# Two attention layers on one core: mixed stages reordered with lags between the engines, and a sum bank opened by its first weigh matmul

### Which function is being tuned?

```python
def _L0_conv_ref(x, ...):                       # layer 0
    g_x, theta_x, phi_x = conv1x1(x, g_w, g_b), conv1x1(x, theta_w, theta_b), conv1x1(x, phi_w, phi_b)
    f_div_C = softmax(einsum('bcn,bcm->bnm', theta_x, phi_x), axis=-1)
    y = einsum('bnm,bcm->bcn', f_div_C, g_x)
    W_y = conv1x1(y, W_w, W_b)
    f_div_C1 = softmax(einsum('bcn,ck->bnk', phi_x, mb) * scale, axis=-1)
    W_y1 = conv1x1(einsum('bnk,ck->bcn', f_div_C1, mb), Wz1_w, Wz1_b)
    return W_y + x + W_y1

def _L1_conv_ref(x, weight):                    # layer 1
    g_x = transpose(x.reshape(B, C, N), (0, 2, 1))
    adj = softmax(einsum('bic,bcj->bij', g_x, xf), axis=-1)
    y = einsum('bij,bjc->bic', adj, einsum('bnc,cd->bnd', g_x, weight))
    return transpose(y, (0, 2, 1)).reshape(B, C, H, W) + x
```

### What does the change do?

In the mixed stages each piece of a projected tile is placed a fixed number of steps after its tile's slot, differently for each engine. Tiles come every 3.25 steps (`TILE_AT`). For a tile in slot T, PE projects theta at T+1 and phi at T+2, ACT evicts them at T+2 and T+3, POOL makes their low parts at T+5, and the row tiles come from T+8. Theta and phi are waited for separately, and their full-precision copies have four buffers in place of two. ACT converts the first two image tiles at the end of the stage ahead. In `graph_fill` the first steps of layer 1's group 1 move into the loop (`GRAPH_FIRST`) from behind it. In the mixed stages POOL splits all four chunks of layer 0 and chunks 0 to 2 of layer 1 (before: 0, 2 and 3 of both). ACT writes the high part of layer 1's values straight from PSUM, which DVE did. The clearing matmul of each group is gone: the first matmul into the sum bank has `start=True`.

```diff
-    POOL_CHUNKS = {..., "edge": ((0, 2, 3), (0, 2, 3))}
-    ROWS0_AT, ROWS1_AT, VALUES0_AT, FILL_TAIL = 6, 2, 6, 6
+    POOL_CHUNKS = {..., "edge": ((0, 1, 2, 3), (0, 1, 2))}
+    FILL_STEPS = 34
+    def fill_step(j):
+        return 13 * j // 4
+    TILE_AT = {fill_step(j): j for j in range(8)}
+    ROW_AT = {}
+    for row in range(32):
+        ROW_AT.setdefault(13 * row // 16, []).append(row)
+    GRAPH_FIRST = {29: 0, 30: 1, 32: 2, 33: 3}
...
-        full32 = sb("full32", [S0, 2, GROUP], F32)
+        full32 = sb("full32", [S0, 4, GROUP], F32)
...
             def weigh(b, layer, g, kt, c, last):
+                opens = kt == 0 and c == 0
+                if opens:
+                    pe.wait_ge(acc_free[layer], group_no(b, g) + 1)
...
-                            mm = pe.matmul(at, part, values, start=False, stop=last, skip_group_check=True)
+                            mm = pe.matmul(at, part, values, start=opens, stop=last, skip_group_check=True)
+                            opens = False
...
-            def clear_sums(b, layer, g):
-                pe.wait_ge(acc_free[layer], group_no(b, g) + 1)
-                pe.matmul(acc_ps[layer][:, 0:ACC[layer]], zero16[:, 0:P], zero16[:, 0:ACC[layer]],
-                          start=True, stop=False, skip_group_check=True)
...
             def fill0(e, u):        # PE
-                kt, c = divmod(u, PER)
-                if c == 0 and kt < NK:
-                    project_image(e, kt)
-                if u >= VALUES0_AT and (u - VALUES0_AT) % PER == 0 and u < VALUES0_AT + NC:
-                    project_values(0, e, (u - VALUES0_AT) // PER)
-                if u >= ROWS0_AT:
-                    rows0(e, u - ROWS0_AT)
+                if u - 1 in TILE_AT:
+                    project_image(e, TILE_AT[u - 1], 0)
+                if u - 2 in TILE_AT:
+                    project_image(e, TILE_AT[u - 2], 1)
+                for row in ROW_AT.get(u - 8, ()):
+                    rows0(e, row)
+                if u - 9 in TILE_AT:
+                    project_values(0, e, TILE_AT[u - 9])
...
             def values32(b, j):     # ACT
+                act.activation(v1[:, j * PER:(j + 1) * PER, 0:C],
+                               v1_ps[:, 0:PER * C].rearrange("p (i c) -> p i c", c=C), ACT.Copy, scale=factor)
...
             def fill0(e, u):        # ACT
-                    if c == 1:
-                        stack_hi(e, kt, 0)
-                    if c == 3:
-                        stack_hi(e, kt, 1)
+                if u - 2 in TILE_AT:
+                    stack_hi(e, TILE_AT[u - 2], 0)
+                if u - 3 in TILE_AT:
+                    stack_hi(e, TILE_AT[u - 3], 1)
...
             def graph_last(b, e, f):    # POOL
-                for kt in range(NK):
-                    if b is not None:
-                        for c in POOL_CHUNKS["edge"][1]:
-                            split(b, 1, g, kt, c)
-                        pool.wait_ge(split_ready[1][3], group_no(b, g) * NK + kt + 1)
-                    if f is not None:
-                        stack0_lo(f, kt)
-                        pool.wait_ge(stack0_ready, group_no(f, kt) + 2)
+                    split(b, 1, g, 0, 0)
+                for u in range(FILL_STEPS):
+                    kt, c = divmod(u + 1, PER)
+                    if b is not None and kt < NK and c in POOL_CHUNKS["edge"][1]:
+                        split(b, 1, g, kt, c)
+                    if f is not None and u - 5 in TILE_AT:
+                        if b is not None:
+                            after_split(1, b, g, min(u + 1, NC - 1))
+                        stack0_lo(f, TILE_AT[u - 5])
```

More of the change, by code:

```diff
@@ L67, in non_local_then_graph @@
     HEAD = 5
-    assert S0 <= 96 and BC == 2 and PER == 4 and NG == NK and B > 2
-    POOL_CHUNKS = {"solo": ((0, 2, 3), (0, 2)), "pair": ((0, 2, 3), (0, 2)), "edge": ((0, 2, 3), (0, 2, 3))}
-    ROWS0_AT, ROWS1_AT, VALUES0_AT, FILL_TAIL = 6, 2, 6, 6
+    assert NK == 8 and S0 <= 96 and BC == 2 and PER == 4 and NG == NK and B > 2
+    POOL_CHUNKS = {"solo": ((0, 2, 3), (0, 2)), "pair": ((0, 2, 3), (0, 2)), "edge": ((0, 1, 2, 3), (0, 1, 2))}
+    FILL_STEPS = 34
[6 more added lines that the diff above has]
+    GRAPH_FIRST = {29: 0, 30: 1, 32: 2, 33: 3}
     def group_no(b, g):
@@ L116, in non_local_then_graph @@
         ones2 = sb("ones2", [C + 2, P], F16)
-        zero16 = sb("zero16", [32, GROUP], F16)
         x_sb = sb("x_sb", [P, N], F32)
         x16 = sb("x16", [P, N], F16)
-        full32 = sb("full32", [S0, 2, GROUP], F32)
+        full32 = sb("full32", [S0, 4, GROUP], F32)
         q0 = sb("q0", [P, N], F16)
@@ L254, in non_local_then_graph @@
         WEIGHTS_IN = len(WEIGHT_LOADS) * 16
-        CONSTS, SETUP = 12, 9
+        CONSTS, SETUP = 11, 9
         exp_upper = [w_exp[n][:, :, :].bitcast(BF16) for n in range(2)]
@@ L441, in step @@
                 col_tile(b, layer, g, t + 2)
-                if t == 0:
-                    clear_sums(b, layer, g)
                 weigh(b, layer, g, kt, c, False)
@@ L498, in turn_peak, with project_image @@
                     .then_inc(peak_psum_ready, 1)
-            def project_image(e, j):
+            def project_image(e, j, i):
                 n = group_no(e, j)
[L504 to L507, removed]
+                if i == 0:
+                    pe.wait_ge(x16_ready, n + 1)
+                    if n > 0:
+                        pe.wait_ge(theta_ready, n)
+                    if j == 0:
+                        pe.wait_ge(acc_free[0], n + 1)
+                else:
+                    pe.wait_ge(phi_ready, n + 1)
                 pe.sem_inc(y_seen, 1)
                 cols = bass.ds(j * GROUP, GROUP)
[L510 to L514, removed]
+                ps, (c0, c1), done = ((theta_ps, WCOLS[0], theta_psum_ready),
+                                      (phi_ps, WCOLS[1], phi_psum_ready))[i]
+                pe.matmul(ps[0:S0, :], w16[:, 0, c0:c1], x16[:, cols], start=True, stop=False)
+                pe.matmul(ps[0:S0, :], w16[:, 1, c0:c1], x16[:, cols], start=False, stop=True)\
+                    .then_inc(done, 1)
             def project_values(layer, b, j):
@@ L598, in fill_alone @@
                 turn_peak(e, weights_loaded, WEIGHTS_IN)
-                for u in range(NC + FILL_TAIL):
+                for u in range(FILL_STEPS):
                     fill0(e, u)
@@ L660, in pair_slot @@
                             else:
-                                turn_rows(0, e, s, max_rows_ready[1], n1 + 1)
+                                turn_rows(0, e, s, bank_max_ready, n0 + 2)
                         if (kt, c) == (3, 1):
@@ L709, in beside @@
                 def beside(u):
[L710 to L713, removed]
+                    for row in ROW_AT.get(u - 2, ()):
+                        rows1(e, row, two_rows)
+                    if u - 4 in TILE_AT:
+                        project_values(1, e, TILE_AT[u - 4])
                     if u == 7 and b is not None:
@@ L718, in beside @@
                             turn_rows(1, b, NG - 1, yt_free[1], group_no(b, NG - 1) + 1)
+                    if u in GRAPH_FIRST:
+                        if f is not None and GRAPH_FIRST[u] == 2:
+                            pe.wait_ge(exp_ready[0], tile0(f, 0, 0) + T[0])
+                        if b is not None:
+                            first_end(1, e, GRAPH_FIRST[u], two_rows,
+                                      lambda: turn_maxima_1(e, 0, yt_free[1], group_no(e, 0) + 1))
+                        else:
+                            first_end(1, e, GRAPH_FIRST[u], two_rows,
+                                      lambda: turn_maxima_1(e, 0, bank_max_ready, group_no(f, 0) + 1))
                 for u in range(NC + BC):
@@ L724, in graph_fill @@
                     elif f is not None:
-                        if b is not None:
[L726 to L730, removed]
-                    beside(u)
-                for k in range(PER):
-                    if f is not None:
-                        first_end(1, e, k, two_rows, lambda: turn_maxima_1(e, 0, bank_max_ready, group_no(f, 1) + 1))
-                    else:
-                        first_end(1, e, k, two_rows, lambda: turn_maxima_1(e, 0, yt_free[1], group_no(e, 0) + 1))
+                        end_step(0, f, 0, u - NC + PER, False,
+                                 lambda: turn_maxima_0(f, 1, max_rows_ready[1], group_no(e, 0) + 1))
+                    beside(u)
             pe.wait_ge(weights_loaded, WEIGHTS_IN)
@@ L839, in stack_hi @@
                 if i == 0:
-                    act.wait_ge(stack0_ready, n + 1)
-                act.activation(full32[:, i, :], ps[0:S0, :], ACT.Identity,
+                    act.wait_ge(stack0_ready, max(n, 1))
+                act.activation(full32[:, 2 * (j % 2) + i, :], ps[0:S0, :], ACT.Identity,
                                scale=factor[0:S0, i:i + 1], bias=b_scaled[0:S0, i:i + 1])
@@ L865, in values32 @@
```

(113 more changed lines are left out.)

### What does the profiler show before the change?

How to read it: one execution, slowest core, us unless ns; L and a number is a source line. 1 busy time by engine, 2 the same in 40 slices (tenths; PEclk the granted TensorE clock), 3 DMA queues, 4 the chain that set the end, 5 groups by cost and what they waited for, 6 DMA issues and landing times.

```text
span 5897.7 us, 131490 instructions
## 1 busy us (share of the span) xinstructions
PE 5213.4 (88%) x54536; PEld 3056.0 (52%) x54536; DVE 4619.3 (78%) x7937; ACT 3399.7 (58%) x5121; POOL 3411.6 (58%) x2998
## 2 busy tenths in 40 slices
PE   6877999779997899978999689996899968999899
PEld 2333556445564455644556345563455634556466
DVE  7878888489884888848888488884898848888676
ACT  4564666546665466644666446664466645666455
POOL 4665666556665566655666456664566645666433
PEclk8887999789997799978999789997899978999899
DMA  0000000000000000000000000000000000000000
GB/s 21 8 7 1 8 7 7 5 2 8 7 7 5 4 7 6 7 5 4 9 7 7 2 4 9 7 7 2 4 9 7 7 2 2 3 4 3 3 5 5
DMA packets 17188, 34.26 MB, mean 6 GB/s; under 512 B 3600, under 2 KB 4304, under 8 KB 16592
## 3 DMA queue, kind: packets, MB, share of 16 engines
q1 hardware_dynamic: 16592, 25.85, 1.5%
HBM read 17.45 MB, written 8.39 MB: 4 GB/s over the span
## 4 chain that ended last, share of the span: by engine, by line
PE 62%; DVE 24%; issue 6%; POOL 5%; ACT 3%; SPq 0%; DMA 0%; POOLq 0%; ACTq 0%; DVEq 0%
PE acc_ps L389 16%; DVE max_part L1178 9%; PE row_ps L341 7%; PE row_ps L338 6%; PE row_ps L342 6%; PE col_ps L365 6%; PE col_ps L366 6%; DVE w_rest L1210 5%; PE col_ps L362 5%; POOL w_rest L965 3%; PE acc_ps L393 2%; PE acc_ps L392 2%; DVE max_cols L1200 1%; PE proj_ps L489 1%; DVE neg_max L1183 1%
## 5 line engine op out<-in xcount | busy, mean ns | idle before, releaser
L965 POOL TENSOR_TENSOR w_rest<-w_exp 128x512 f16<-128x512 f32 x2616 | 3013.9, 1165 | 2093.0 <-ACT w_exp L764 2058.4
L764 ACT ACTIVATE w_exp<-col_ps,scales 128x512 f32<-128x512 f32 x4096 | 2814.2, 687 | 2210.7 <-PE col_ps L366 1426.4
L1178 DVE TENSOR_REDUCE max_part<-row_ps 128x1 f32<-128x512 f32 x4096 | 2754.1, 685 | 1010.6 <-PE row_ps L338 506.5
L389 PE MATMUL acc_ps<-v,w_exp 128*128 128x65 f16 (+1 forms) x14336 | 1766.2, 210 | 321.3 <-POOL w_rest L965 251.6
L389 PEld LDWEIGHTS acc_ps<-v,w_exp 128*128 128x128 bf16 x14336 | 1263.1, 100 | 1014.8 <-POOL w_rest L965 363.6
L389 PE MATMUL acc_ps<-v,w_rest 128*128 128x65 f16 (+1 forms) x14336 | 1752.4, 209 | 0.0
L389 PEld LDWEIGHTS acc_ps<-v,w_rest 128*128 128x128 f16 x14336 | 1225.4, 101 | 432.8 <-issue 53.3
L1210 DVE TENSOR_TENSOR w_rest<-w_exp 128x512 f16<-128x512 f32 x1480 | 1217.2, 826 | 74.8 <-ACT w_exp L764 73.4
L338 PE MATMUL row_ps<-k,q 96*128 96x512 f16 x2048 | 860.6, 421 | 117.0 <-DVE max_part L1178 99.1
L341 PE MATMUL row_ps<-k1a,q1a 128*128 128x512 f16 x2048 | 817.3, 399 | 64.2 <-DVE max_part L1178 57.2
L362 PE MATMUL col_ps<-q,k 98*128 98x512 f16 x2048 | 826.8, 404 | 2.8 <-ACT w_exp L764 2.7
(11 more groups left out here) (159 smaller groups left out, 4731.9 us busy)
## 6 DMA issues: line engine op xcount, KB each, us to landing
x_sb<-x_dram SPq DMA_DIRECT2D x128, 128.0 KB, 2.8
out_dram<-out_sb SPq DMA_DIRECT2D x64, 128.0 KB, 2.4
w_stat<-wstat_dram SPq DMA_DIRECT2D x1, 192.0 KB, 2.4
w_proj<-weights_dram SPq DMA_DIRECT2D x1, 144.0 KB, 2.6
bank<-bank_dram SPq DMA_DIRECT2D x1, 128.0 KB, 2.1
g_bias<-g_bias_dram SPq DMA_DIRECT2D x1, 64.0 KB, 2.3
ident<-ident_dram SPq DMA_DIRECT2D x1, 64.0 KB, 2.2
w_out<-out_w_dram SPq DMA_DIRECT2D x1, 32.0 KB, 2.2
```

The costliest lines, as they stand in the source:

```text
L389: mm = pe.matmul(at, part, values, start=False, stop=last, skip_group_check=True)
L764: act.activation(w_exp[layer][:, t % PER, :], col_bank_of(layer, t, two_cols(b, layer, g)), ACT.Exp, scale=by).then_inc(exp_ready[layer], 1)
L965: pool.tensor_tensor(w_rest[layer][:, c, :], w_exp[layer][:, c, :], upper(exp_upper[layer], c, 0, GROUP), ALU.subtract)\
L1178: v.tensor_reduce(max_part[layer][:, i, kt:kt + 1], row_bank_of(layer, i, two), AX_X, ALU.max)\
```

### What were the times without the change?

| | before |
| --- | --- |
| time, median of 3 runs | 5900.7 us (5900.55 to 5930.29) |
| the profiled execution | 5899.47 us, span 5897.7 us |
| busy share of the span | PE 88%, DVE 78%, ACT 58%, POOL 58% |
| mean granted PE clock | 0.917 |
| projection matmuls of the image third in line (inside `graph_last`) | in the stretch from 1080 to 1180 us |
| projection matmuls of the image after it begin | between 1800 and 1820 us |
| clearing matmuls (L432) | 128 |

### What did the forecast say?

The prediction took a ring of waits among PE, ACT and POOL to hold the mixed stages. Opening it was counted as 350 us and dropping the clears as about 20, together 370 us: 5530 us, between 5390 and 5700.

### What happened to the run time?

The edit saved 4.5% of the run time.

The kernel after took 5645.05 us (median of 4 runs, 5636.7 to 5651.88) beside 5900.62 us for the kernel before (median of 4). The ratio estimated from the runs is 0.9551, 95% interval 0.9517 to 0.9585; the two medians alone give 0.9567. That is 256 us less, inside the predicted range and 115 us above the predicted 5530.

What follows compares the result with a forecast made beforehand.

Steps and rivals of the forecast that it cites:

- graph_last: Mixed stage graph_last: with the ring open, ACT's own work, some 52 us, is longest; about 80 us where 115 passed.
- graph_fill: Mixed stage graph_fill: DVE, with row maxima, copies and normalising but without its splits, comes to about 66 us; 80 where 105 passed.
- The first and the last mixed stages: Mixed stages outside the six full periods: some 40 us saved, beside 360 us for the full periods.
- the ring: Mixed stages: ACT waits 57.0 us for PE, POOL 32.2 for ACT, PE 25.4 for POOL; the lags should open it.
- The clears: Clearing matmuls dropped: 0.2 us for each of 98 at the full clock of the pair slots, about 20 us saved.
- The way to a slower kernel: Mixed stages: ring only handed on, POOL's splits and ACT's copies cost some 13 us in seven periods; about 5970 us; slower 0.07.
- the 350: All mixed stages: 360 us from six full periods plus some 40 at first and last, counted as 350 in all.

### Why the prediction held in its range and missed its middle

**The main cause** is what was forecast: in the mixed stages POOL's list had pieces that wait for ACT standing ahead of the splits that PE needs, and the change put them a few steps later. The length of a stage is taken here between the ends of ACT's evictions of the sum banks. Moving the low parts of the projected tiles in graph_last, in the kernel before (with four buffers, a looser wait of ACT to use them, and row tiles two steps later), cut that stage from 102.2 to 75.2 us on the mean of six periods and the whole kernel to 0.9759 of its time. Moving them back alone, three steps earlier in POOL's list of the kernel after, took the stage from 74.1 to 95.6 us and the kernel from a ratio of 0.9551 to 0.9734. Of the 253 us between the two profiled spans, 168 us are that stage's. Over half of it came through PE's clock: in one period the stage shrank from 104 to 74 us, PE's busy time in it from 71.86 to 54.86 us with about as many matmuls, and the granted clock went from 0.69 to 0.88.

**graph_last, where 35 us a period were forecast (115 to 80 us):** measured 102.2 to 74.1 us, 28 us. The mechanism was right and the old stage was read too long: the cut at the ends of the sum evictions puts its tail into the next stage. What ends the waits now is DVE: PE waits 13.9 us a stage for the chunk that DVE splits, 3.3 for POOL's.

**graph_fill, which the prediction let DVE's sum of work (66 us) set, 80 us where 105 passed:** this step failed. DVE's sum does not set the stage. The stage took 94 us with DVE busy for 78 us before the change and for 72 after it, 94 us with eight splits put back on DVE (73 us), and 104 us with one of POOL's pieces moved two steps earlier (71 us). On the mean graph_fill took 93.3 us before and 94.6 after; counted with the first pair slot behind it, since the change carried work from there into it, 168.9 us after for 181.5 us before in a full period, 13 us and not 25. As far as the runs show, these came largely through POOL's place again: that piece, the low part of layer 1's inputs, cost 10 us a stage when it was moved earlier in the kernel after, 59 us in six periods of the 76 gained there. Its move in the kernel before was not tried. What is left in the stage is a handover: DVE idles 21.9 us of 94 ahead of its row maxima, nearly all for PE's row matmuls, while PE waits 16 us for DVE to free a row bank (10.5 for layer 0, 5.5 for layer 1), and the clock is 0.76. That the single row bank for each layer is the limit was read from these waits, not tested. The Trainium skill, page "Perfetto Trace Analysis", section "Identifying the Most-Contended Engine", says to optimise the engine with the highest occupancy first; by that rule DVE (72 of 94 us) was the one to relieve here, and the times of this stage with 78, 73, 72 and 71 us on DVE do not bear it out.

**The first and the last mixed stages, taken at some 40 us:** this term failed too. The first mixed stage grew by 4 us and the first pair slot behind it lost 12, so 8 us were gained. The last one, without a new image, kept its 45 us. In the first no group of layer 1 runs beside the projections, and in the last no projections run beside the group of layer 1: in that last one PE's weight loads waited 2.3 us for POOL's splits before the change, where in a full period they waited 29.1. So the ring that gave most of the gain had little to open there; the saving of a full period was carried over to stages that lack one side of it.

**The clears, forecast 20 us at 0.2 us each:** the term was right in kind, and a clear costs more, 0.3 us: without its two clears an undisturbed pair slot takes 75.0 us for 75.6, and with them put back it took 75.6. But in the kernel after the other 42 slots, behind the first of each period, are together still 4 us longer than before. More pieces of half clock fall into them, 104 us in all for 38 before, and the prediction had no term for that.

**The way to a slower kernel** (POOL pays for eight more splits, ACT for eight more copies) did not come: both had room, POOL being busy 56 of 94 us and ACT 45 after the change.

So 370 us was forecast as 350 and 20. In place of the 350 the six full periods brought 168 and 76 and the first and last stages about 8, and the clears' gain was returned. The range was wide enough to hold these misses, which lay nearly all on the same side.

### What carries over to other kernels?

An engine that is busy under half of a stage can still set its pace by the order of its list: look for an instruction that waits for a later product of another engine and stands ahead of one whose input has long been ready (here a split that began 4.0 us after its exponential ended). Move that piece behind, by as many steps as its producer needs, and give it the buffers to be late. Price such a stage by its chain of waits, not by the largest sum of work: the sum came near in one stage (80 us forecast, 74 measured) and failed in the next.

### What did the runs show of the hardware?

DVE's small copies vary fivefold with what POOL does. A cast of 128x128 (L1205) takes 0.23 us at its shortest and 1.22 us at its longest. In the timeline of the kernel after, a long one and a short one:

```profile
1789.64 1.15 POOL L1008 TENSOR_TENSOR q<-full,q 32x512 f16<-32x512 f32 x1
1789.69 1.18 DVE L1205 CAST v<-v 128x128 f16<-128x128 f32 x1
1790.84 1.15 POOL L1011 TENSOR_TENSOR k<-full,k 32x512 f16<-32x512 f32 x1
1790.91 1.23 DVE L1207 TENSOR_TENSOR v<-v,v 128x128 f16<-128x128 f32 x1
1792.06 0.68 DVE L1244 TENSOR_TENSOR w_rest<-w_exp 128x512 f16<-128x512 f32 x1
...
1792.80 0.23 PE L401 MATMUL acc_ps<-v,w_exp 128*128 128x129 f16 x1 [3.69 <-DVE w_rest L1244]
```

```profile
1799.47 0.23 DVE L1205 CAST v<-v 128x128 f16<-128x128 f32 x1
1799.73 0.29 DVE L1207 TENSOR_TENSOR v<-v,v 128x128 f16<-128x128 f32 x1
```

Of the 64 such casts in the trace, the ten over 0.6 us all started while a POOL instruction had at least 0.5 us still to run, and each ended 0.09 us after it (above 1790.87 for 1790.79; the subtraction behind the cast, 1792.14 for 1791.99). The other 54 took 0.23 to 0.27 us and started while POOL was idle or in the last 0.2 us of an instruction. The two long pieces ahead of DVE's split (1.18 and 1.23 us for 0.23 and 0.29) put it 1.9 us later, by an estimate from these lines, and it is that split for which PE idles 3.69 us here. The Trainium skill, page "SBUF — State Buffer", section "SBUF: two separate sides", states that GpSimd and a DVE instruction that is in a two-port mode, or has two SBUF inputs, share a pair of ports, that whichever starts first holds the pair for its whole instruction, and that the other blocks; these lines agree.

PE's clock also fell inside pair slots, where it had been 1.00 for over 400 us. In the kernel after, in windows of 4 us, PE was busy 4.00, then 2.76 of 4 with no idle stretch over 0.71 us, and then the clock was granted at 0.52, between its two levels of 1.2 and 2.4 GHz:

```profile
984.00:988.00 4.00, 4.00 (x49) 2.61 (x47) 3.83 (x9) 2.69 (x5) 2.26 (x3) 1.00 0.00 0
988.00:992.00 4.00, 2.76 (x39) 1.65 (x36) 3.03 (x8) 2.12 (x4) 2.96 (x3) 1.00 0.00 0
992.00:996.00 4.00, 4.00 (x26) 2.04 (x24) 1.29 (x2) 1.97 (x3) 1.11 (x2) 0.52 0.02 6
996.00:1000.00 4.00, 3.67 (x48) 2.48 (x47) 1.29 (x2) 2.17 (x4) 0.77 (x1) 0.63 0.00 0
```

Such a slot took 77.4 us where its neighbours took 75.0. It comes in some periods and not in others. With the clearing matmuls put back, the 42 pair slots behind the first of each period stood at half clock for 171 us in place of 104, and were some 26 us longer than the clears alone account for.
